# Routed experts with an attention-like filter: token rows and router logits from one product, ranks on GpSimd, attention chains moved

## The edit

In phases 0 to 5 the four transposes of a block and its eight products with the router's weights (8 columns each) become eight products, of the high and the low part of the state, with one matrix of 136 columns: the identity and the two parts of the router's weights. Two tiles of 128 tokens go at a time over `spare`, and ScalarE copies 272 columns to the token rows, logits included; the rows grow from 133 to 141 columns. For these phases the logits' sum, six differences instead of 16 comparisons, and the ranks are done on GpSimd, at steps 8 and 9; VectorE keeps the largest logit, the gap and the argument of tanh. Steps of count, ranks, places and of the 16 scatters move (the last from 42 to 33). In phases 1 to 3 the attention chains stand at steps 18 to 33 and 32 to 45 instead of 2 to 14 and 22 to 41. Some tiles share memory, and `restart` is bf16. The first `row_gates` of the diff is in the part of GpSimd, the second in that of VectorE, and `rows_and_logits` in that of TensorE.

```diff
 SORTED = {
-    "P": (43, 45, 51, 53), "P copy": (46, 48, 53, 57), "P split": (44, 46, 49, 55),
-    "P logits": (46, 51, 54, 57), "I": (46, 52, 55, 59), "I copy": (49, 55, 59, 62),
+    "P": (43, 45, 51, 53), "P split": (44, 46, 49, 55), "R": (47, 48, 50, 51, 54, 55, 57, 58),
+    "R copy": (50, 51, 53, 54, 57, 58, 60, 61), "I": (46, 52, 56, 59), "I copy": (49, 55, 59, 62),
     "I split": (47, 56, 59, 63), "G": 49, "G copy": 52, "ema": (22, 25, 27, 30, 34, 36), "ema tanh": 36,
-    "A": 39, "A add": 41, "gates": (7, 8, 8, 10), "tanh": 13, "weights": 15, "count": 16, "ranks": 15,
-    "places": (17, 18), "pairs": (22, 22), "order": 23, "pick": 27, "jobs": 31, "table": 35,
-    "scatter": (19, 20, 20, 20, 21, 23, 24, 24, 25, 27, 31, 33, 35, 35, 40, 42), "ema 2": (2, 3, 4, 5, 6, 9),
-    "ema tanh 2": 8, "A 2": 11, "A add 2": 14}
+    "A": 39, "A add": 41, "gates": (8, 9, 11, 13), "tanh": 16, "weights": 16, "classes": 13, "count": 13, "ranks": 13,
+    "places": (15, 16), "pairs": (21, 22), "order": 23, "pick": 27, "jobs": 31, "table": 35,
+    "scatter": (17, 18, 18, 19, 20, 21, 22, 23, 24, 25, 26, 28, 29, 31, 32, 33), "ema 2": (2, 3, 4, 5, 6, 9),
+    "ema tanh 2": 8, "A 2": 11, "A add 2": 14,
+    "ema 3": (18, 20, 22, 24, 27, 29), "ema tanh 3": 29, "A 3": 31, "A add 3": 33,
+    "ema 4": (32, 34, 36, 38, 39, 41), "ema tanh 4": 41, "A 4": 43, "A add 4": 45}
...
+            def row_gates(n, part):
...
+                if part == 0:
+                    pool.wait_ge(spare_free, T_TURN["R", key[1], NT // PAIR_TILES - 1] + 1)
+                    pool.wait_ge(gate_ready, n)
+                    pool.wait_ge(class_step, CLASS_STEPS * (key[1] + 1))
+                    by_hi, by_lo = (rows[g][:, :, P + k * E:P + (k + 1) * E] for k in range(2))
+                    pool.tensor_tensor(lg[:], by_hi, bg_bc[:, r:r + 1, :].broadcast_to([P, NT, E]),
+                                       ALU.add).then_inc(row_gate_step, 1)
+                    pool.wait_ge(row_gate_step, g0 + 1)
+                    pool.tensor_tensor(lg[:], by_lo, lg[:], ALU.add).then_inc(row_gate_step, 1)
+                    pool.wait_ge(row_gate_step, g0 + LOGITS_SUMMED)
+                    for a, first in enumerate((0, 3, 5)):
+                        later = E - 1 - a
+                        pool.tensor_tensor(gaps[:, :, first:first + later], lg[:, :, a + 1:E],
+                                           lg[:, :, a:a + 1].broadcast_to([P, NT, later]),
+                                           ALU.subtract).then_inc(row_gate_step, 1)
+                if part == 1:
...
+                    pool.tensor_scalar(beaten[:, :, 0:PAIRS_OF_E], gaps, 0.0, None, ALU.is_gt).then_inc(row_gate_step, 1)
...
+                    pool.tensor_scalar(half_sel[:], rank[:], 2.0, 0.5, ALU.is_lt, ALU.mult).then_inc(row_gate_step, 1)
...
+            def row_gates(n, part):
...
+                if part == 2:
+                    dve.wait_ge(row_gate_step, g0 + LOGITS_SUMMED)
+                    dve.tensor_reduce(top1[:], lg[:], AX_X, ALU.max).then_inc(gate_step, 1)
...
+                if part == 3:
+                    dve.wait_ge(row_gate_step, g0 + ROW_GATE_STEPS)
...
+            def rows_and_logits(name):
+
+                p, k = name[1:]
+                g, r = PHASES[p]
+                pe.wait_ge(cur_ready, S_TURN["P", p, k * PAIR_TILES // TILES] + 1)
+                pe.wait_ge(picked_wg, r + 1)
+                for i, t in enumerate(tiles_at(name)):
+                    here = slice(t * P, (t + 1) * P)
+                    dst = spare[:, i * XL:(i + 1) * XL]
+                    pe.matmul(dst, cur_hi[g][:, here], ident_wg[:], start=True, stop=False)
+                    ins = pe.matmul(dst, cur_lo[g][:, here], ident_wg[:], start=False, stop=True)
+                ins.then_inc(spare_full, 1)
```

More of the change, by code:

```diff
@@ L35 @@
 TR = 4
-RW = 133
+LOGITS = 2 * E
+XL = P + LOGITS
+ID_COL = XL
+GATE_COL = XL + 1
+RW = XL + 1 + E
 WIDE = RW + P
-ID_COL = 128
-GATE_COL = 129
+PAIR_TILES = 2
 LN_EPS = 1e-05
@@ L45 @@
 GATE_STEPS = 10
+ROW_GATE_STEPS = 12
+LOGITS_SUMMED = 2
+ROW_ARG_STEPS = 3
+PAIRS_OF_E = E * (E - 1) // 2
 CLASS_STEPS = 3
@@ L133 @@
     "first gates": ((0, 0, 1, 1), (9, 9, 10, 10), (27, 28, 29, 29)), "first tanh": (3, 12, 31),
[3 rows of a table removed]
-    "sorted G copy": 60, "gates": (24, 24, 26, 27), "tanh": 28, "weights": 28, "count": 28, "ranks": 27,
+    "first weights": (3, 11, 30), "G": (4, 12, 30, 38), "G copy": (6, 14, 34, 42), "P split": (23, 36, 53, 68),
+    "R": (26, 27, 37, 39, 57, 58, 69, 70), "R copy": (29, 30, 40, 42, 60, 61, 72, 73), "pick weights": 20,
+    "I": (55, 61, 59, 63), "I copy": (58, 64, 62, 66), "I split": (59, 63, 63, 67), "sorted G": 60,
+    "sorted G copy": 63, "gates": (24, 24, 26, 27), "tanh": 28, "weights": 28, "classes": 28, "count": 28, "ranks": 27,
     "places": (31, 32), "pairs": (43, 45), "order": 46, "pick": 49, "jobs": 49, "table": 52,
@@ L168 @@
     for _b in range(NB):
-        T_AT["P", _p, _b] = ph(_p, steps_of(_p)["P"][_b])
         T_AT["I", _p + 1, _b] = ph(_p, steps_of(_p)["I"][_b])
@@ L173 @@
         if _p in FINAL_PHASES:
+            T_AT["P", _p, _b] = ph(_p, SORTED["P"][_b])
             ADD_AT["P", _p, _b] = ph(_p, BEFORE_LAST["P add"][_b])
         else:
-            COPY_AT["P", _p, _b] = ph(_p, steps_of(_p)["P copy"][_b])
             S_AT["P", _p, _b] = ph(_p, steps_of(_p)["P split"][_b])
-            L_AT["P", _p, _b] = ph(_p, steps_of(_p)["P logits"][_b])
+            for _k in range(_b * TILES // PAIR_TILES, (_b + 1) * TILES // PAIR_TILES):
+                T_AT["R", _p, _k] = ph(_p, steps_of(_p)["R"][_k])
+                COPY_AT["R", _p, _k] = ph(_p, steps_of(_p)["R copy"][_k])
     T_AT["G", _p + 1, 0] = ph(_p, steps_of(_p)["sorted G" if _p == 0 else "G"])
@@ L182 @@
 for _b, _p in enumerate(EMA_PHASE):
-    _second = " 2" if EMA_PHASE[:_b + 1].count(_p) < EMA_PHASE.count(_p) else ""
-    _ema, _tanh, _t, _add = (SORTED[key + _second] for key in ("ema", "ema tanh", "A", "A add"))
+    _first = EMA_PHASE[:_b + 1].count(_p) < EMA_PHASE.count(_p)
+    _turn = (" 2" if _first else "") if _p == EMA_PHASE[-1] else (" 3" if _first else " 4")
+    _ema, _tanh, _t, _add = (SORTED[key + _turn] for key in ("ema", "ema tanh", "A", "A add"))
     EMA_AT[_b], EMA_TANH_AT[_b] = [ph(_p, n) for n in _ema], ph(_p, _tanh)
@@ L215 @@
 G_TURN = {gate.key: n for n, gate in enumerate(GATES)}
+FIRST_ROW_GATE = G_TURN["P", 0, 0]
 def gate_of(name):
@@ L234, in sort_steps @@
     return {p: ph(p - 1, n) if isinstance(n, int) else [ph(p - 1, k) for k in n] for p, n in found.items()}
-COUNT_AT, RANK_AT, PLACE_AT = sort_steps("count"), sort_steps("ranks"), sort_steps("places")
+CLASSES_AT, COUNT_AT, RANK_AT, PLACE_AT = sort_steps("classes"), sort_steps("count"), sort_steps("ranks"), sort_steps("places")
 PAIRS_AT, ORDER_AT, PICK_AT = sort_steps("pairs"), sort_steps("order"), sort_steps("pick")
@@ L242 @@
 MISC = [(place, "logits", name) for name, place in L_AT.items()]
-MISC += [(gate.parts[0] - 1.5, "gates", n) for n, gate in enumerate(GATES)]
+MISC += [(gate.parts[0] - 1.5, "gates", n) for n, gate in enumerate(GATES) if gate.key[0] == "N"]
 for _p in SORT_GATE:
@@ L257 @@
 assert all(MISC.index(("logits", gate.key[:-1] + (gate.key[-1] + k,))) < MISC.index(("gates", n))
-           for n, gate in enumerate(GATES) for k in range(gate.nb))
+           for n, gate in enumerate(GATES) if gate.key[0] == "N" for k in range(gate.nb))
 JC = {"hi": (0, 18), "lo": (18, 36), "coef": (36, 54), "unit": (54, 57), "number": (57, 62)}
@@ L317, in ema_and_routed_ffn_kernel @@
         wg_split = sb("wg_split", [P, R, 2, E], F32R)
+        ident_wg = sb("ident_wg", [P, XL], F32R)
         bg_bc = sb("bg_bc", [P, R, E])
-        side = sb("side", [P, P])
+        ema = sb("ema", [P, T])
+        side = ema[:, 2 * P:3 * P]
         cols = sb("cols", [P, ROWS])
@@ L333, in ema_and_routed_ffn_kernel @@
         below = sb("below", [P, NT, E])
-        below_sel = sb("below_sel", [P, NT, E])
+        below_sel = rank
         gap = sb("gap", [P, NT])
@@ L341, in ema_and_routed_ffn_kernel @@
         so_far = sb("so_far", [P, CLASSES, NT], BF16)
-        restart = sb("restart", [P, CLASSES, NT])
+        restart = sb("restart", [P, CLASSES, NT], BF16)
         before_m = sb("before_m", [P, P], BF16)
@@ L357, in ema_and_routed_ffn_kernel @@
         number_m = sb("number_m", [BHE, BHE], BF16)
-        number_f = sb("number_f", [BHE, BHE])
+        number_f = ema[0:BHE, 3 * P:3 * P + BHE]
         in_a = sb("in_a", [BHE, 3, CLASSES])
@@ L368, in ema_and_routed_ffn_kernel @@
         lower = sb("lower", [P, E, E])
-        mv = sb("mv", [P, B * TILES, 2])
-        rstd = sb("rstd", [P, B * TILES])
-        minus_mean = sb("minus_mean", [P, B * TILES])
+        mv = ema[:, 0:2 * B * TILES].rearrange("p (t k) -> p t k", k=2)
+        rstd = ema[:, 2 * B * TILES:3 * B * TILES]
+        minus_mean = ema[:, 3 * B * TILES:4 * B * TILES]
```

(95 more changed lines are left out.)

## What the kernel has to compute

```python
B, S, H, F, E, R, TOPK = (4, 256, 128, 512, 4, 4, 2)
cur = x                                   # layer-normed input, 8 x 512 tokens of 128
for r in range(R):
    flat = cur.reshape(-1, h)
    logits = flat @ Wg[r] + bg[r]
    vals, idx = jax.lax.top_k(logits, TOPK)
    w = jax.nn.softmax(vals, axis=-1)
    cw = jnp.sum(jax.nn.one_hot(idx, E, dtype=flat.dtype) * w[..., None], axis=1)
    hmid = jax.nn.gelu(jnp.einsum('nh,ehf->enf', flat, W1) + b1[:, None, :])
    y = jnp.einsum('enf,efh->enh', hmid, W2) + b2[:, None, :]
    cur = cur + jnp.einsum('ne,enh->nh', cw, y).reshape(b, s, h)
# attention part: a causal convolution of the same input with two decaying exponentials,
# plus the input times omega, through silu; x + attention + experts is the output
```

## The kernel as it stood

| | |
|---|---|
| median of three runs | 622.66 us (621.4 to 629.33) |
| profiled execution | 622.33 us, span 620.6 us |
| PE (TensorE matmul) busy | 590.0 us, 95% |
| ACT (ScalarE) busy | 506.9 us, 82% |
| DVE (VectorE) busy | 477.4 us, 77% |
| POOL (GpSimd) busy | 394.5 us, 64% |
| instructions | 11145 |
| chain that ended last | PE 52%, POOL 18%, DMA 10%, DVE 6%, issue 6%, ACT 4% |

### Its profile

How to read it: one execution, slowest core, us unless ns; L and a number is a source line. 1 busy time by engine, 2 the same in 40 slices (tenths; PEclk the granted TensorE clock), 3 DMA queues, 4 the chain that set the end, 5 groups by cost and what they waited for, 6 DMA issues and landing times.

```text
span 620.6 us, 11145 instructions
## 1 busy us (share of the span) xinstructions
PE 590.0 (95%) x3284; PEld 494.6 (80%) x3284; DVE 477.4 (77%) x1081; ACT 506.9 (82%) x982; POOL 394.5 (64%) x404
## 2 busy tenths in 40 slices
PE   8899999999999999999999999999999999899893
PEld 7578887878887888788887888788888888678882
DVE  6997966689976998689986998659765875567673
ACT  4889788888897879888897879878897888678882
POOL 6657478452884568744784568757786668586254
PEclk9989999999999999999999999999999999999997
DMA  8411034665967689666966789677877789789961
GB/s 225 118 29 41 2 97 123 227 227 211 350 248 243 243 314 361 223 236 250 353 252 209 276 325 358 209 260 285 335 279 242 269 317 378 231 247 317 366 230 34
DMA packets 74009, 148.01 MB, mean 238 GB/s; under 512 B 8743, under 2 KB 42718, under 8 KB 69470
## 3 DMA queue, kind: packets, MB, share of 16 engines
q1 hardware_dynamic: 66116, 135.17, 61.0%
q0 software_dynamic: 7360, 11.87, 6.8%
q10 hardware_dynamic: 474, 0.28, 0.2%
HBM read 37.42 MB, written 13.14 MB: 81 GB/s over the span
## 4 chain that ended last, share of the span: by engine, by line
PE 52%; POOL 18%; DMA 10%; DVE 6%; issue 6%; ACT 4%; SPq 2%; POOLq 1%; DVEq 0%; ACTq 0%
POOL sorted_rows L877 9%; PE z L1576 8%; PE y L1603 7%; PE y L1600 7%; PE y L1601 7%; PE z L1586 7%; PE z L1583 7%; POOL state L857 5%; PE spare L1498 4%; DMA w_job<-w_all 3%; PE misc L1520 2%; DMA rows<-sorted_rows 2%; DVE h_lo L1395 2%; POOL wide_rows L877 2%; PE misc L1519 2%
## 5 line engine op out<-in xcount | busy, mean ns | idle before, releaser
L1395 DVE TENSOR_TENSOR h_lo<-z,h_hi 128x512 fp32r<-128x512 f32 (+1 forms) x432 | 250.6, 592 | 80.0 <-ACT h_hi L1042 77.7
L1040 ACT ACTIVATE z<-z,w_job 128x512 f32<-128x512 f32 (+1 forms) x368 | 213.4, 580 | 53.5 <-PE z L1586 40.0
L1042 ACT CAST h_hi<-z 128x512 fp32r<-128x512 f32 (+1 forms) x432 | 221.8, 513 | 13.7
L857 POOL TENSOR_TENSOR state<-state,weighted 128x512 f32<-128x512 f32 (+1 forms) x90 | 108.5, 1205 | 77.3 <-DVE weighted L1320 76.1
L1576 PE MATMUL z<-cur_hi,w_job 128*128 128x512 f32 (+2 forms) x368 | 137.1, 372 | 1.7 <-DMA w_job<-w_all 1.7
L1603 PE MATMUL y<-h_lo,w_job 128*128 128x512 f32 (+1 forms) x368 | 130.0, 353 | 5.7 <-DVE h_lo L1395 5.6
L1583 PE MATMUL z<-cur_hi,w_job 128*128 128x512 f32 (+2 forms) x368 | 128.6, 349 | 0.0
L1600 PE MATMUL y<-h_hi,w_job 128*128 128x512 f32 (+1 forms) x368 | 128.5, 349 | 0.0
L1586 PE MATMUL z<-cur_lo,w_job 128*128 128x512 f32 (+2 forms) x368 | 128.5, 349 | 0.0
L1601 PE MATMUL y<-h_hi,w_job 128*128 128x512 f32 (+1 forms) x368 | 128.3, 349 | 0.0
L877 POOL DMA_INDIRECT sorted_rows<-rows,position_i x96 | 101.8, 1060 | 31.8 <-issue 16.6
(11 more groups left out here) (177 smaller groups left out, 786.1 us busy)
## 6 DMA issues: line engine op xcount, KB each, us to landing
w_job<-w_all SPq DMA_DIRECT2D x35, 1026.5 KB, 5.5
w_job<-w_all SPq DMA_DIRECT2D x57, 514.5 KB, 5.6
w_job<-w_all SPq DMA_DIRECT2D x57, 512.0 KB, 5.0
gate_bc<-gate_rows SPq DMA_DIRECT2D x71, 256.0 KB
rows<-sorted_rows SPq DMA_DIRECT2D x24, 266.0 KB, 4.3
gate_bc<-gate_rows SPq DMA_DIRECT2D x37, 128.0 KB
sorted_rows<-rows,position_i POOLq DMA_INDIRECT x96
rows<-wide_rows SPq DMA_DIRECT2D x4, 266.0 KB, 4.7
```

The source lines that it names most:

```text
L857: pool.tensor_tensor(state[job.g][:, cols_at], before, weighted[:, j % TR, 0:job.n], ALU.add).then_inc(added, 1)
L1040: nc.scalar.activation(zs, zs, ACT.Gelu_apprx_tanh, bias=bias).then_inc(gelu_done, 1)
L1042: nc.scalar.copy(h_hi[:, s % ZR, 0:job.n], zs).then_inc(hi_act, 1)
L1395: dve.tensor_tensor(h_lo[:, s % ZR, 0:job.n], zs, hs.bitcast(F32), ALU.subtract).then_inc(lo_done, 1)
```

## Measured

Change in run time: +0.33%.

The changed kernel takes 625.5 us (median), the kernel before 623.37 us in the same comparison; the ratio is 1.0033, with a 95% interval of 1.0017 to 1.0049. The change costs 0.3%, where 612 us was forecast. The profiled execution has a span of 623.2 us, against 620.6.

What follows compares the result with a forecast made beforehand. TensorE was taken to bound the middle of a phase, so its work beside the experts' products and its waiting gaps count. From 622.7 us, minus 9, minus 3, plus 2 gave 612.7, say 612 us, range 602 to 627.

Steps and rivals of the forecast that it cites:

- The merged products: Router blocks, phases 0 to 5: eight products of 136 columns take 0.9 to 1.0 us instead of 1.33, saving 9 us.
- The strongest way to the other side: Merged products at four cycles a column: 0.23 us each, 1.85 a block, adding 12 us, 633 in all; no separate chance.
- The gaps: TensorE's waits, 7.0 us for h_lo: less VectorE work and a moved attention chain in phases 1 to 3 return 3 us.
- leaves the crowded start: Phases 1 to 3: one attention chain moves away from the phase's start, counted within the 3 us of smaller gaps.
- The cost of GpSimd: About twelve more small GpSimd operations a phase, later splits holding merged products, and one shared PSUM tile: 2 us lost.

## Looking back

### Why the prediction was wrong

The forecast was 612 us, from three terms: 9 us less by the merged products, 3 us less by smaller gaps of TensorE, 2 us more by work moved to GpSimd and by the shared PSUM tile. 625.5 us were measured, 0.3% over the kernel before: inside the stated range of 602 to 627, but the change costs time where it was to save it.

**The main cause** is the first attention chain of phases 1 to 3, at steps 18 to 33 instead of 2 to 14. Its first scan, a VectorE operation that runs through 512 columns and mostly takes 1.2 us, comes where VectorE is only some 0.1 us ahead of TensorE and where an addition of GpSimd stretches it to 2.5 us. TensorE then waits 1.8 us in each of the three phases. With this chain alone put back, and all else of the change in place, the kernel took 614.04 us: 1.4% under the kernel before, where the changed kernel is 0.3% over it, so the move of one chain costs 1.7%, about 11 us. TensorE's wait for the low part of the hidden layer fell from 10.6 to 4.8 us by it, in phases 1 to 3 from 8.0 to 0.8. Up to 3 us of the 11 are the granted clock's, by estimate: it was 0.986 on the average of the changed kernel's runs and 0.992 with the chain back. Of the three stretches of halved clock in the changed kernel's profile one is in a phase with a moved chain; whether the two others come of the chain is open.

**The merged products: right.** They were forecast to run at 0.11 us each, 0.9 to 1.0 us a block instead of 1.33. The trace shows 0.40 us for two tiles and 0.05 behind them, 0.90 a block, 10.3 us less of TensorE. Adding one such product for each tile, 10.6 us of TensorE, to the kernel with both chains put back made it 8 us slower (6 to 11 by the intervals), so their gain is by estimate some 8 us of the kernel's time. The strongest way to the other side, four cycles a column at 136 columns, did not happen.

**The gaps: wrong, and the step that failed.** The prediction said that one chain "leaves the crowded start" of the phase and that 3 us of TensorE's waits come back. There was no wait to win there: of the 7.0 us that the kernel before waited for low parts of the hidden layer, 2.9 are in phases 1 to 3, all at steps 19 and 23, none at steps 2 to 14. And the prediction put the cost of the place where the chain lands at nothing, without a reason. A step of a job of 256 tokens takes TensorE 0.7 us, and its low part already takes VectorE 0.41; a scan takes 1.2 us more, and at step 18 VectorE comes from the sort's classes, counts and positions with a lead of some 0.1 us. The other scans of the moved chains fall in short steps too, but behind a lead of 0.55 us or more, and no wait follows at the next step. The waits for the low part grew from 7.0 to 10.6 us. The kernel before with only the chains moved was 1.0% slower (629.8 us), so the move costs by itself, although 3.9 us of waits in that run come from a collision of transposes that the changed kernel doesn't have.

Two things add to it in the changed kernel. First, the sort is sooner there, and a state addition of GpSimd of 1.28 us begins 0.14 us behind the scan's start: the scan takes 2.51 us instead of 1.22. These 1.3 us are the larger part of the wait of 1.8 us, by estimate. With the sort at its old steps and the chains moved the scan took 1.22 us and the kernel 622.41 (0.1% under the kernel before), but TensorE still waited 1.4 us at this place, since there the positions come just ahead of the scan. That the two engines hold each other up on their way to SBUF is what the Trainium skill's page "GPSIMD Engine Reference" says (section 1, Specifications: shared interfaces, contention with VectorE instructions of two SBUF inputs); the trace agrees, as the scan has two such inputs. Second, behind the wait of 1.77 us in phase 3 the granted clock was 0.50, 1.2 GHz, for 3.4 us.

**The cost of GpSimd: undersized.** 2 us were forecast for later low parts, later ranks and the PSUM tile. With chains and sort at their old steps, that is with the merged products, the ranks on GpSimd and the small moves that came with them, the kernel took 620.79 us, ratio 0.9959: 2.6 us were left of the 8, so by this difference some 5 were lost. The waits for sorted rows, for the low part of the state and for the counts of the classes rose there from 2.5 to 9.6 us together, and all waits of TensorE from 21.1 to 26.4. That these come from GpSimd's new work is argued from who is waited for; no run takes that work away alone. The sooner sort, which the prediction left out of its sum, is what takes care of the first of them: adding it gave 616.53 us, and the wait for sorted rows fell from 5.3 to 1.7 us. It leaves the others in phases 5 and 6: up to 1.9 us for the low part of the state and 1.8 us for the counts.

So the change is about 8 us of gain by fewer products, about 4 by the sooner sort and perhaps 2 by the second chain's new place (not clear of the noise), some 5 lost with the work on GpSimd and what else moved with it, and some 11 lost to one chain. These parts come from different runs, and sort and chain act on each other: putting the sort back made the kernel 3 us faster with the chains moved and 4.3 us slower with the chains in place. The granted clock differs too between the first two, 0.993 against 0.986, which alone could be these 3 us.

### What to carry to other kernels

When work is moved along a pipelined schedule, look first whether anything waits where it leaves, and then how far the engine is ahead of its consumer where it lands: the time by which its longest single operation holds it back has to come out of that lead. Here an ordinary scan of 1.2 us, with no other large work in its step, was followed by no wait behind a lead of 0.55 us or more, and a stretched one behind a lead of 0.1 us cost 1.8 us; neither a free share of busy time over the phase nor the length of a step alone told these places apart. All that stands in the same step counts with it. Products of 8 and of 136 columns stood equally far apart, 0.11 us, so the eight wide products cost what the eight narrow ones had, and what went away is in the main the time of the four transposes, 0.35 of the 0.43 us. Products put onto a TensorE that is 95% busy cost about three quarters of their time. A change that moves several things is worth timing part by part: here one chain's place in the table took back more than all the rest brought.

### What was not expected of the hardware

Either of the two engines can be the one that is held up. The scan of step 18 began 0.14 us ahead of GpSimd's addition and took 2.51 us, while the addition took its 1.28. In phase 4 a scan began 0.16 us ahead of an addition, and there the scan took 1.21 us and the addition 2.14. Timelines of VectorE and of GpSimd, kernel after:

```profile
344.85 1.21 DVE L1432 TENSOR_TENSOR_SCAN ema<-ema_q,xn_T 128x512 f32<-128x512 f32 x1
```

```profile
345.01 2.14 POOL L883 TENSOR_TENSOR state<-state,weighted 128x512 f32<-128x512 f32 x1 [0.18 <-DVE weighted L1420]
```

What decides it isn't shown; GpSimd was busy with an indirect DMA just ahead of the first and idle for 0.18 us ahead of the second.

Small operations can be held up as long as large ones. In phase 6 of the kernel after, the operation on 48 columns that marks the classes took 2.03 us, while in the other phases it took 0.23. It began during an indirect DMA of GpSimd, 0.64 us ahead of an addition of 1.28 us, and ended 0.11 us behind the addition's end:

```profile
498.12 2.03 DVE L1318 SCALAR_TENSOR_TENSOR member<-half_sel 128x48 bf16<-128x48 f32 x1
```

```profile
497.76 0.99 POOL L911 DMA_INDIRECT rows<-out_dram,ident_i  x1 [0.16 <-issue]
498.76 1.28 POOL L883 TENSOR_TENSOR state<-state,weighted 128x512 f32<-128x512 f32 x1
```

The addition can't be the whole reason, since the operation should have ended before it began. TensorE waited 1.77 us for the counts of the classes behind it. Nor does each wait of that length lower the clock: the waits of 1.78 us in phases 1 and 2 of the kernel after had a granted clock of 1.00 behind them, that of 1.77 us in phase 3 one of 0.50.
